# Maxima split on VectorE, rows 8 partitions apart in three places, entry 0 filled by transfers

## The edit

The split of the maxima moves from GpSimd to VectorE and stands one slot of its queue earlier against the maxima (`AHEAD` falls from 8 to 7). Its turn goes into a spare part of the bank `ps_pv`, no longer into one of the two banks of the exponentials; so does the turn of y. The rows of a head stand 8 partitions apart instead of in blocks, so that one part of one operand goes by one transfer instead of two, and the shift of a half entry by one instead of two, with a fourth part of zeros. The part's transfers are issued as soon as that part exists. Entry 0 is filled by 16 transfers (13 of SyncE, 3 of ScalarE); `copy_block` and its selecting matrices go. `rows` has three places. The two weight matrices are loaded in four pieces each by SyncE, and their sums, rounding, clipping and turns stand in later slots.

```diff
-MASK_ROW = HD * len(SEGMENTS)
-SHIFT_ROW = MASK_ROW + 2
-AUG = HALF - MASK_ROW
+STEP = 8
+MASK_ROW, SHIFT_ROW = 6, 7
+AUG = 128 // STEP
+SHIFTS = 4
...
-        PE_ENTRY = {"shift0": 5 - AHEAD, "shift1": 9 - AHEAD, "att": 10, "back": 12, "y_turn": 18, "up0": 19, "up1": 21,
-                    "h_turn": 28, "down": 32}
-        DVE_ENTRY = {"att": 11, "back": 13, "y_max": 16, "silu0": 20, "silu1": 22, "h_max0": 23, "h_max1": 24, "down": 33}
-        POOL_ENTRY = {"nm0": 4 - AHEAD, "nm1": 8 - AHEAD, "y": 13, "y_quant": 16, "h_quant": 24}
+        PE_ENTRY = {"shift0": -3, "shift1": 1, "att": 10, "back": 12, "y_turn": 17, "up0": 19, "up1": 21,
+                    "h_turn": 27, "down": 30}
+        DVE_ENTRY = {"nm0": 3 - AHEAD, "nm1": 7 - AHEAD, "att": 11, "back": 13, "y_max": 15, "silu0": 20, "silu1": 22,
+                     "h_max0": 23, "h_max1": 24, "down": 31}
+        POOL_ENTRY = {"y": 13, "y_quant": 15, "h_quant": 24}
         PE_PAIR = {"k": -10, "q": -9}
         DVE_PAIR = {"stats": -14}
         ACT_PAIR = {"k": -10, "q": -9, "hi_k": -9, "hi_q": -8, "mid_k": -8, "mid_q": -7}
         POOL_PAIR = {"xn": -14, "mask_k": -10, "mask_q": -9, "rest_k": -9, "rest_q": -8, "low_k": -8, "low_q": -7}
+        ROWS_AT = -8
         V_PE, V_DVE = -7, -6
-        W_AT = {"w_total": -3, "w_round1": 0, "w_round2": 1, "w_clip": 3, "w_turn1": 9, "w_turn2": 11}
-        LAST = U * (B - 1) + 34
+        W_AT = {"w_sum1": 1, "w_sum2": 3, "w_total": 5, "w_round1": 7, "w_round2": 8, "w_clip1": 8, "w_clip2": 9,
+                "w_turn1": 12, "w_turn2": 14}
+        W_DVE = {"w_total": 6}
+        LAST = U * (B - 1) + 32
...
-        MIX = ("shift0", "shift1", "y_turn", "h_turn")
-        ON_VEC = ("v", "att", "back", "up0", "up1", "down")
-        VEC_END = {"v": "v", "att": "att", "back": "back", "silu0": "up0", "silu1": "up1", "down": "down"}
+        MIX = ("h_turn",)
+        ON_VEC = ("w_total", "v", "att", "back", "up0", "up1", "down")
+        VEC_END = {"w_total": "w_total", "v": "v", "att": "att", "back": "back", "silu0": "up0", "silu1": "up1", "down": "down"}
...
+            def part_to_rows(queue, o, p, k, cols, done):
+                for g, by in enumerate(SEGMENTS):
+                    if by[o] == k:
+                        queue.dma_start(rows[g::STEP, p % PLACES, :, o, cols], parts[:, o, k, cols]).then_inc(done, 16)
...
+            def pair_part(p, n):
+                k, o = n // 2, 1 - n % 2
+                sp.wait_ge(S[("qk_hi", "qk_mid", "qk_low")[k]], 2 * p + 2 - o)
+                part_to_rows(sp, o, p, k, pair_cols(p), qk_rows[p])
...
+                    if at == -4:
+
+                        if p >= PLACES:
+                            sp.wait_ge(S["exp_full"], exp_at[("exp", 2 * U * (p - PLACES + 1) - 1)] + 1)
+                        sp.wait_ge(S["aug_set"], 2)
+                        aug_to_rows(p, slice(0, 2 * T), aug_rows[p])
+                    if 0 <= at < 2 * PARTS:
+                        pair_part(p, at)
+                if s + AHEAD < 2 * PIECES:
+                    load_weights(s + AHEAD)
...
-            def split_shift(b, half):
-
-                pool.wait_ge(S["vec_out"], vec_end[("max", 2 * (U * b + UQ * (half + 1)) - 1)] + 1)
-                if b >= 1:
-                    pool.wait_ge(S["exp_full"], exp_at[(f"shift{half}", b - 1)] + 1)
-                src = nmx[:, b % 2, :, U * half:U * (half + 1)]
-                to = [nm3[:, half].rearrange("t c (i k u) -> t k c i u", i=2, k=PARTS)[:, k] for k in range(PARTS)]
-                src4 = src.rearrange("t c (i u) -> t c i u", i=2)
-                rest4 = nm_rest[:].rearrange("t c (i u) -> t c i u", i=2)
-                link(nc.gpsimd.tensor_copy(to[0], src4))
-                link(nc.gpsimd.tensor_tensor(rest4, src4, to[0], ALU.subtract))
-                link(nc.gpsimd.tensor_copy(to[1], rest4))
-                nc.gpsimd.tensor_tensor(to[2], rest4, to[1], ALU.subtract).then_inc(S["nm_ready"], 1)
...
+            for k, done in ((1, "first_mid"), (2, "first_low")):
+                act.wait_ge(S[done], 2)
+                for g, by in enumerate(SEGMENTS):
+                    if by[0] == k:
+                        act.dma_start(rows[g::STEP, 0, :, 0, 0:T], parts[:, 0, k, 0:T]).then_inc(S["entry0_rows"], 16)
...
+            def copy_shift(b, half):
+                if b >= 1:
+                    act.wait_ge(S["shift_in"], 16 * (2 * b - 1 + half))
+                nc.scalar.activation(negm[:, half, :], ps_pv[0:NM, SHIFT_COL:SHIFT_COL + T // 2].bitcast(BF16),
+                                     ACT.Copy).then_inc(S["shift_out"], 1)
+                act.wait_ge(S["shift_out"], 2 * b + half + 1)
+                dst = rows[SHIFT_ROW::2 * STEP, b // 2 % PLACES, UQ * half:UQ * (half + 1), 0, (b % 2) * T:(b % 2 + 1) * T]
+                act.dma_start(dst, negm[:, half, :]).then_inc(S["shift_in"], 16)
...
-                    if s == 0:
-                        act.wait_ge(S["w_sum"], 2)
+                    if s == 2:
+                        act.wait_ge(S["aug_set0"], 4)
+                        act.wait_ge(S["aug_set"], 2)
...
+                if s % 4 == 1:
+
+                    if shifts_before(s):
+                        act.wait_ge(S["shift_turned"], shifts_before(s))
+                    if ys_before(s):
+                        act.wait_ge(S["y_turned"], ys_before(s))
+                    for what, i in of_entry(PE_ENTRY, s):
+                        if what in ("shift0", "shift1"):
+                            copy_shift(i, int(what[-1]))
...
-                        half, n = int(what[-1]), exp_at[(what, i)]
-                        act.wait_ge(S["exp_full"], n + 1)
-                        if i >= 1:
-                            act.wait_ge(S["shift_in"], 32 * (2 * i - 1 + half))
-                        nc.scalar.activation(negm[:, half, :], ps_exp[0:NM, n % 2, 0:T // 2].bitcast(BF16),
-                                             ACT.Copy).then_inc(S["mix_out"], 1)
-                        act.wait_ge(S["mix_out"], mix_at[(what, i)] + 1)
-                        for j in range(2):
-                            dst = rows[HALF * j + SHIFT_ROW:HALF * j + SHIFT_ROW + PARTS, i // 2 % 2, UQ * half:UQ * (half + 1), 0,
-                                       (i % 2) * T:(i % 2 + 1) * T]
-                            act.dma_start(dst, negm[j * NM // 2:(j + 1) * NM // 2, half, :]).then_inc(S["shift_in"], 16)
...
+            def split_shift(b, half):
+
+                dve.wait_ge(S["vec_out"], vec_end[("max", 2 * (U * b + UQ * (half + 1)) - 1)] + 1)
+                dve.wait_ge(S["nm_clear"], 1)
+                if b >= 1:
+                    dve.wait_ge(S["shift_turned"], 2 * b - 1 + half)
+                src = nmx[:, b % 2, :, U * half:U * (half + 1)].rearrange("t c (i u) -> t c i u", i=2)
+                to = [nm3[:, half].rearrange("t c (i k u) -> t k c i u", i=2, k=SHIFTS)[:, k] for k in range(PARTS)]
+                rest = nm_rest[:].rearrange("t c (i u) -> t c i u", i=2)
+                link(nc.vector.tensor_copy(to[0], src))
+                link(nc.vector.tensor_tensor(rest, src, to[0], ALU.subtract))
+                link(nc.vector.tensor_copy(to[1], rest))
+                nc.vector.tensor_tensor(to[2], rest, to[1], ALU.subtract).then_inc(S["nm_ready"], 1)
...
+                    if half == 0:
+                        if q:
+                            pe.wait_ge(S["pv_copied"], q // 2)
+                        pe.wait_ge(S["shift_out"], shifts_before(2 * q + 2))
+                        if ys_before(2 * q + 2):
+                            pe.wait_ge(S["y_out"], ys_before(2 * q + 2))
...
-                bank = take_exp((f"shift{half}", b))
+                if b == 0 and half == 0:
+                    pe.wait_ge(S["qk_evac"], 2)
+                    pe.wait_ge(S["eye"], 2)
+                else:
+                    pe.wait_ge(S["shift_out"], 2 * b + half)
                 pe.wait_ge(S["nm_ready"], 2 * b + half + 1)
                 for c in range(DC):
-                    ins = nc.tensor.transpose(bank[0:NM, 64 * c:64 * (c + 1)].bitcast(BF16), nm3[:, half, c, :], identb[:])
-                ins.then_inc(S["exp_full"], 1)
+                    to = ps_pv[0:NM, SHIFT_COL + 64 * c:SHIFT_COL + 64 * (c + 1)].bitcast(BF16)
+                    ins = nc.tensor.transpose(to, nm3[:, half, c, :], identb[:])
+                ins.then_inc(S["shift_turned"], 1)
```

More of the change, by code:

```diff
@@ L43, in gated_block @@
     UQ = U // 2
-    NM = 2 * PARTS * UQ
+    NM = 2 * SHIFTS * UQ
+    PLACES = 3
+    PIECES = 4
     with ExitStack() as ctx:
@@ L78, in gated_block @@
         sel = sb("sel", [128, O_COLS], F32)
-        copies = sb("copies", [128, 2, PARTS, U, 128], BF16)
-        aug_sel = sb("aug_sel", [AUG, 128], BF16)
-        rows = sb("rows", [128, 2, U, 2, 2 * T], BF16)
+        rows = sb("rows", [128, PLACES, U, 2, 2 * T], BF16)
         qk = sb("qk", [128, 2, 2 * T], F32)
         parts = sb("parts", [128, 2, PARTS, 2 * T], BF16)
```

(133 more changed lines are left out.)

161 lines of the change are left out of this document (61 added, 100 removed).

## The program it belongs to

```python
q, k, v = Wq @ layernorm(x) + bq, Wk @ ctx + bk, Wv @ ctx + bv   # per entry: 128 x 256
dot = mask * (q_h^T k_h / sqrt(8)) - (1 - mask) * 1e6            # 16 heads, 256 x 256
amap = softmax(dot) * mask
x = x + tanh(g_xattn) * concat_h(v_h amap^T)
y = layernorm(x)                                                  # over the 256 columns
h = silu(act_quant(y) @ weight_quant(W1)^T)
x = x + tanh(g_ffn) * (act_quant(h) @ weight_quant(W2)^T)
```

## Where the time went without the edit

| what | value |
|---|---|
| time, median of 3 runs (lowest to highest) | 315.39 us (314.1 to 315.66) |
| the profiled execution's own time | 315.26 us |
| its span | 313.3 us |
| mean granted TensorE clock | 0.735 |
| busy: TensorE, VectorE, ScalarE, GpSimd | 194.4 (62%), 138.0 (44%), 125.1 (40%), 118.2 (38%) us |
| row maxima on VectorE, 128 operations | 82.4 us busy, mean 686 ns |
| exponentials on ScalarE, 64 operations | 64.2 us busy, mean 1021 ns |
| copying matmuls of entry 0, 48 | 12.1 us busy |
| scores for the exponentials: first and last start | 55.2 and 277.2 us |
| scores for the maxima: first start | 30.45 us |

### Its profile

One profiled execution on the slowest core, in us unless ns is written; L12 is line 12 of the kernel. 1 busy time (PEld: TensorE's weight loads), 2 busy tenths in 40 slices (PEclk: granted clock), 3 DMA queues, 4 the chain that ended last, 5 costly groups with the idle time before them and its releaser, 6 DMA issues.

```text
span 313.3 us, 4297 instructions
## 1 busy us (share of the span) xinstructions
PE 194.4 (62%) x1469; PEld 85.7 (27%) x1469; DVE 138.0 (44%) x272; ACT 125.1 (40%) x175; POOL 118.2 (38%) x265
## 2 busy tenths in 40 slices
PE   1069968456378767674866576466855763977143
PEld 0033323112154242132322322123323221425022
DVE  5042554445147624743457156334681571243330
ACT  0032262855156753432357236123552462563021
POOL 4425383853004761134417711062133116052721
PEclk9995555779589975756599659695895597595775
DMA  4972012534200425500005055200000000000000
GB/s 121 329 271 34 2 47 52 72 75 97 35 4 0 59 38 76 95 10 2 0 5 67 12 94 80 39 19 2 2 8 12 2 2 17 5 4 15 17 17 17
DMA packets 15640, 14.50 MB, mean 46 GB/s; under 512 B 1890, under 2 KB 15092, under 8 KB 15604
## 3 DMA queue, kind: packets, MB, share of 16 engines
q1 hardware_dynamic: 12096, 10.70, 18.1%
q10 hardware_dynamic: 3524, 3.54, 3.5%
HBM read 5.65 MB, written 1.05 MB: 21 GB/s over the span
## 4 chain that ended last, share of the span: by engine, by line
PE 31%; POOL 18%; DVE 16%; issue 12%; ACTq 6%; DMA 5%; ACT 5%; SPq 4%; POOLq 1%; DVEq 0%
DVE nmx L757 9%; PE ps_exp L972 5%; DMA rows<-negm 5%; PE ps_max L964 4%; SPq L261 4%; PE ps_max L1002 4%; PE ps_max L1034 4%; PE ps_pv L991 3%; PE ps_exp L877 3%; POOL hq L448 2%; DVE hb L799 2%; DVE hs L804 2%; ACTq L626 2%; POOL ys L426 1%; POOL hs L444 1%
## 5 line engine op out<-in xcount | busy, mean ns | idle before, releaser
L757 DVE TENSOR_REDUCE nmx<-ps_max 128x2 f32<-128x512 f32 x128 | 82.4, 686 | 113.7 <-PE ps_max L964 113.7
L593 ACT ACTIVATE probs<-ps_exp 128x1024 f32<-128x1024 f32 x64 | 64.2, 1021 | 54.9 <-PE ps_exp L972 42.0
L991 PE MATMUL ps_pv<-probs,v_aug 128*32 128x256 f32 x512 | 52.4, 490 | 1.8 <-ACT probs L593 1.4
L964 PE MATMUL ps_max<-rows 64*128 64x256 bf16 x256 | 32.9, 345 | 16.4 <-issue 6.7
L972 PE MATMUL ps_exp<-rows 64*128 64x256 bf16 x256 | 31.0, 329 | 17.0 <-DMA rows<-negm 12.5
L306 POOL TENSOR_SCALAR rstd<-mv 128x1 f32<-128x1 f32 (+1 forms) x13 | 3.2, 247 | 69.7 <-DVE mv L790 56.9
L1017 PE MATMUL ps_exp<-identb,nm 128*24 128x128 bf16 x32 | 5.1, 252 | 28.7 <-POOL nm L416 28.7
L1034 PE MATMUL ps_max<-w1T,yT 128*128 128x512 bf16 x32 | 14.4, 548 | 12.4 <-DVE attT L777 6.6
L964 PEld LDWEIGHTS ps_max<-rows 64*128 64x128 bf16 x256 | 13.5, 115 | 28.0 <-issue 13.5
L640 ACT ACTIVATE hb<-ps_max,ys 128x512 f32<-128x512 f32 x16 | 11.0, 688 | 24.5 <-PE ps_max L1034 24.5
L972 PEld LDWEIGHTS ps_exp<-rows 64*128 64x128 bf16 x256 | 8.0, 100 | 41.0 <-DMA rows<-negm 15.5
(11 more groups left out here) (133 smaller groups left out, 281.8 us busy)
## 6 DMA issues: line engine op xcount, KB each, us to landing
rows<-parts SPq DMA_DIRECT2D x72, 64.0 KB
w_nat<-in_L_ffn_W ACTq DMA_DIRECT2D x2, 1024.0 KB, 14.0
rows<-aug SPq DMA_DIRECT2D x12, 128.0 KB, 4.5
c_sb<-in_ctx ACTq DMA_DIRECT2D x8, 128.0 KB, 9.3
out<-x_sb SPq DMA_DIRECT2D x8, 128.0 KB, 1.7
mask_b<-in_mask_Bx1x_fk SPq DMA_DIRECT2D x1, 768.0 KB, 11.3
rows<-parts SPq DMA_DIRECT2D x24, 32.0 KB
x_sb<-in_x SPq DMA_DIRECT2D x1, 512.0 KB, 13.9
```

The source lines that it names most:

```text
L593: nc.scalar.activation(probs[:, s % PROBS, :], ps_exp[:, exp_at[("exp", s)] % 2, :], ACT.Exp).then_inc(S["exp_done"], 1)
L757: nc.vector.tensor_reduce(nmx[:, b % 2, :, u // UQ * U + hh * UQ + u % UQ], ps_max[:, at % VEC, :].rearrange("t (c s) -> t c s", c=DC), AX ...
L964: ins = nc.tensor.matmul(bank[:, c * T:(c + 1) * T], at_rows(0, b, h)[:, c * 128:(c + 1) * 128], at_rows(1, b, h), start=True, stop=True)
L991: ins = nc.tensor.matmul(ps_pv[32 * j:32 * j + 32, 0:T], v_aug[:, b // 2 % 2, v0:v0 + 32], probs[:, g % PROBS, o:o + T], start=(half == 0 ...
```

## Expected

The prediction took chains of hand-overs, not one engine, to bound the kernel where the change acts. It summed 315.4 - 12 - 4 - 9 + 4 + 2 = 296.4 us and forecast 296 us, between 281 and 311.

## On the chip

Faster: a run takes 17.6% less time than it did.

The change takes the kernel from 315.22 to 260.14 us (medians of 4 runs each, 258.77 to 262.87 after); the ratio is 0.8243, with a 95% interval of 0.8201 to 0.8284. The profiled span falls from 313.3 to 258.4 us, by 54.9.

What follows compares the result with a forecast made beforehand.

Steps and rivals of the forecast that it cites:

- The steady part's waits: TensorE's waits before the shift's turn (28.7 us) and for its transfer (12.5 us); 9 us taken off, the rest overlapping or in the start.
- The start: Up to the first exponentials: 12 us off for copies, issues and weight sums, and 4 us for the clipping.
- entry 0's copies: At the start, 48 copying matmuls of entry 0, 12.1 us busy, go against 16 transfers; part of the 12 us off.
- the issues: SyncE's 24 issues for entry 1's rows become 12, taking some 7 us out of the chain; part of the 12 us.
- the wait for the weight sums: At the start, ScalarE's exponentials no longer wait for both weight sums; part of the 12 us off.
- the clipping: Clipping of the weights no longer stands in front of the split on GpSimd: 4 us off; the work comes back later.
- entry 0's issues hide under the split into parts: At the start, the issues of the 16 transfers replacing entry 0's copying matmuls were to hide mostly under the split.
- The added 6 us: Costs added: 4 us of VectorE's splits on the chain, 2 us for TensorE waiting at the bank shift, y and products share.
- the 13 forecast: Sixteen splits of four operations put about 13 us on VectorE, 4 us of them counted on the chain.

## Afterwards

### Why the prediction was wrong

It forecast the direction, 296 us (281 to 311); measured are 260.14, a gain of 55 where it summed 19. Four points (the exponentials are ScalarE's 64 operations, eight for each entry, numbered from 0):

- **The steady part's waits were mis-sized; this is the step that failed most.** It saw TensorE's 28.7 us before the turn, waiting for GpSimd, and 12.5 us for the shift's transfer, and took 9 us of them, since "much of that overlaps with other waits or falls in the start". The trace says otherwise: of the 28.7 only 1.95 us (1.55 and 0.40) fall in the first 100 us; the other six waits, 3.86, 3.89, 6.36, 1.71, 5.95 and 5.02 us, stand one in each entry, where TensorE has nothing to overlap them with, as it works in order. Between exponentials 16 and 56 alone TensorE's waits in the kernel before are:

```profile
PE ps_exp L1017 <- POOL nm L416: 21.8, 5, 6.4
PE ps_exp L972 <- DMA rows<-negm: 7.0, 2, 4.3
```

   In the changed kernel 1.9 us for the split and none for the transfer are left there, and the five entries went from 151.0 to 127.6 us, by 23.4.
- **The start was under-read.** It took 12 us for entry 0's copies, the issues and the wait for the weight sums, and 4 us for the clipping; the first exponential came 23.4 us earlier. Missing was ScalarE's queue: the reordering of the biases stood behind 16 issues and a table load until 16.46 us, and TensorE waited 10.7 us for it. With ScalarE's issues put back in the changed kernel, and the biases behind them, the first exponential came 6.7 us later and the kernel took 7.8 us longer: without this part the start would have become 16.7 us shorter instead of 23.4. The clipping gave little: in the kernel before it held up one split by 3.87 us at 67.63 us, behind the first exponential, and TensorE waited 0.40 us for that split and 2.3 us for the shift's transfer behind it. That entry 0's issues hide under the split into parts was wrong as well: 12 of SyncE's 13, 6.36 to 14.14 us, are on the chain. ScalarE's queue in the kernel before (timeline: start us, us, engine, line):

```profile
4.35 0.46 ACTq L489 DMA_DIRECT2D w_nat<-in_L_ffn_W  x1
...
9.13 3.15 ACTq L493 DMA_DIRECT2D w_nat<-in_L_ffn_W  x1
12.31 2.82 ACTq L496 DMA_DIRECT2D c_sb<-in_ctx  x4
15.17 1.28 ACT L499 ACT_TABLE_LOAD   x1 [15.17 <-issue]
16.46 0.41 ACT L499 ACTIVATE bias_p<-bias_r 2x128 f32<-2x128 f32 x1
```

   and in the changed kernel, where VectorE does it:

```profile
4.10 0.22 DVE L687 COPY bias_p<-bias_r 2x128 f32<-2x128 f32 x1
```

- **The added 6 us did not show.** The splits took 14.7 us of VectorE, near the 13 forecast, and its busy time rose by some 11 us (138.0 to 148.7), but VectorE had room: only 2.7 us of TensorE's waits for the split fall after the start. Waits of the products for ScalarE's copies out of the shared bank did come, 16 us of them. They are not the shift's turn in that bank: with the turn back in the exponentials' banks 14.8 us of them stayed, and the kernel took 259.6 us. What they cost was not told apart.
- **Where rows lie was not priced.** The prediction counted issues. With the rows in blocks again, and every transfer of rows, mask and shift from entry 1 on in two, the kernel took 299.79 us. Of the 39.7 us more, 20.7 fall between exponentials 0 and 16, where the doubled issues hold up a load by 12 us, so the count has its price in the start. Between exponentials 16 and 56, 17.8 us, the number of the pairs' transfers has none: with twice as many from the second pair on, but the rows 8 apart, that stretch took 128.1 us and the kernel 262.6.

The main cause: the shift's way from the maxima to the rows set the pace of the steady part, and both of its obstacles had to go. In GpSimd's queue the split stood behind the rounding of older entries: back there, the changed kernel took 283.86 us, and with the split moved to the front of its slot in that queue, and nothing else changed, the kernel before took 297.47 us. And the shift's transfer, in two issues, stood behind row transfers in blocks that filled half of the transfer engines. The stretch from exponential 16 to 56 shows that neither is enough: 151.0 us before, 136.6 with the split alone moved ahead in the kernel before, 144.8 in the changed kernel with the split alone undone, 145.4 with the blocks and second transfers alone restored, 127.6 with both obstacles gone. That the blocks themselves, and not the shift's second transfer, make up most of the second obstacle is argued from the engines' busy shares and not shown by a run of its own. The costs of split, blocks and start overlap, so they do not add up to 55. With that pace set, the earlier start reached the end; in the kernel before, with ScalarE's late loads issued by SyncE and the biases on VectorE, the exponentials started 6.6 us earlier and the end gained nothing (314.33 us).

### What to carry to other kernels

Where an engine that works in order waits once in each period for a result, look at what stands ahead of that result's producer in its own queue, issues of transfers included; moving it forward by one line in the kernel before gave 18 us here. Price a transfer by the time that its engines need for a byte, as the rows of the DMA share show it, as well as by its issues: what waits behind it can be the small transfer on the chain, or a load that stands behind it in the same queue. A gain ahead of a stage that has its own pace is given back there, so mend the pace first.

### What the runs showed of the hardware

Transfers of 64 KB into 8 partitions kept 0.5 of the engines busy at 73 GB/s where the partitions are neighbours, and 0.37 at 105 GB/s where they are 8 apart.

A cast of 128 x 16 on VectorE takes 0.18 us in the median, but 1.75 where GpSimd had begun to clear a tile (timeline of the changed kernel):

```profile
24.23 1.85 POOL L415 MEMSET v_aug<- 128x2080 f32 x1
24.35 1.75 DVE L779 CAST nm<-nm_rest 128x16 bf16<-128x16 f32 x1
```

It ended with the clearing, at 26.1 us. The Trainium skill (SBUF — State Buffer, SBUF: two separate sides) says that the two engines share a pair of ports, and that a VectorE operation in a mode that uses both of its ports and a GpSimd operation hold it one at a time, each for its whole instruction; the trace agrees.
